# Whole-row selection passes, a logits chunk behind the transposes and a mean factor by ScalarE in a top-p graph kernel

**Trace summary.** The page is one execution under the profiler, slowest core; times in us unless marked ns, Lnnn a source line. Parts: engine busy times, 40 slices in busy tenths (PEclk is TensorE's granted clock), DMA queues, the critical chain, the costliest instruction groups (busy, mean ns, idle before and its releaser), DMA issues.

```text
span 1910.8 us, 37016 instructions
## 1 busy us (share of the span) xinstructions
PE 1571.2 (82%) x11874; PEld 1368.0 (72%) x11874; DVE 1634.7 (86%) x3626; ACT 1296.0 (68%) x1162; POOL 1276.7 (67%) x2323
## 2 busy tenths in 40 slices
PE   6658888889488889889499889888888888988864
PEld 2447777777477777778458778777777777887764
DVE  6489988988898888887657999999999999999977
ACT  5758777777377777776157677777767667777723
POOL 2477777777457777776006777777777777777753
PEclk9879999999799999999799999999999999999987
DMA  2322222222122222222001422222222222322221
GB/s 62 89 86 86 74 78 73 84 79 84 53 75 73 84 79 84 84 84 70 21 1 38 146 84 87 82 72 73 79 78 87 82 81 87 90 83 74 75 71 45
DMA packets 158450, 144.04 MB, mean 75 GB/s; under 512 B 16752, under 2 KB 157168, under 8 KB 158192
## 3 DMA queue, kind: packets, MB, share of 16 engines
q1 hardware_dynamic: 158192, 141.17, 25.1%
HBM read 139.00 MB, written 2.10 MB: 74 GB/s over the span
## 4 chain that ended last, share of the span: by engine, by line
POOLq 34%; DVE 23%; issue 19%; PE 10%; DVEq 6%; ACT 2%; DMA 2%; POOL 2%; ACTq 1%; SPq 0%
POOLq L205 31%; DVE e L552 7%; DVE cand L570 5%; DVE win L567 5%; PE pv L947 3%; PE sacc L911 3%; DVEq L633 2%; DMA s_ring<-in_adj_t 2%; DVE cand L591 1%; DVEq L611 1%; PE aux L933 1%; PE sacc L871 1%; DVE top L582 1%; ACT junk L429 1%; ACTq L423 1%
## 5 line engine op out<-in xcount | busy, mean ns | idle before, releaser
L447 ACT ACTIVATE pt<-aux 128x512 f32<-128x512 f32 x512 | 286.3, 595 | 333.0 <-PE aux L933 309.1
L421 ACT ACTIVATE junk<-e,stats 128x4096 uint8<-128x4096 f32 x128 | 474.7, 3709 | 30.9 <-POOL stats L253 26.5
L933 PE MATMUL aux<-ident,e 128*128 128x128 f32 x2048 | 322.4, 285 | 119.1 <-ACT pt L447 77.7
L412 ACT ACTIVATE e<-e,stats 128x4096 f32<-128x4096 f32 x64 | 237.4, 3710 | 183.0 <-DVE e L552 182.6
L570 DVE MAX8 cand<-win 128x8 f32<-128x256 f32 x1040 | 352.8, 411 | 9.5
L933 PEld LDWEIGHTS aux<-ident,e 128*128 128x128 f32 x2048 | 249.1, 147 | 137.0 <-ACT pt L447 76.3
L567 DVE SCALAR_TENSOR_TENSOR win<-e,stats 128x2048 f32<-128x2048 f32 x128 | 301.5, 2355 | 47.9 <-POOL stats L331 37.0
L947 PE MATMUL pv<-xaE,pt 128*128 128x129 f32 x2048 | 285.6, 285 | 55.8 <-DVE hE L702 55.8
L947 PE MATMUL pv<-hE,pt 128*128 128x129 f32 x2048 | 285.3, 284 | 51.1 <-DVE xaE L698 51.1
L911 PE MATMUL sacc<-hE,s_ring 128*128 128x129 f32 x2048 | 290.1, 281 | 39.6 <-DVE xf L714 33.4
L947 PEld LDWEIGHTS pv<-xaE,pt 128*128 128x128 f32 x2048 | 263.3, 200 | 64.5 <-DVE hE L702 62.5
(11 more groups left out here) (176 smaller groups left out, 2100.4 us busy)
## 6 DMA issues: line engine op xcount, KB each, us to landing
s_ring<-in_adj_t SPq DMA_DIRECT2D x1024, 128.0 KB, 2.1
e<-in_x SPq DMA_DIRECT2D x4, 512.0 KB, 6.0
out<-e SPq DMA_DIRECT2D x8, 256.0 KB, 2.3
win<-in_u_t SPq DMA_DIRECT2D x4, 64.0 KB, 1.9
ident<-in_ident SPq DMA_DIRECT2D x1, 64.0 KB, 5.8
w<-in_w_tt SPq DMA_DIRECT2D x1, 64.0 KB, 3.5
k_hi<-in_gain SPq DMA_DIRECT2D x1, 64.0 KB, 9.2
k_hi<-in_shift SPq DMA_DIRECT2D x1, 64.0 KB, 5.3
```

The costliest lines, as they stand in the source:

```text
L421: a_(junk[:], ring(s, t)[:], ACT.Sign, bias=m[f"t{n}"][:, v:v + 1], scale=-1.0, accum_out=m[f"g{n}"][:, v:v + 1]).then_inc((g0_ready, g1_r ...
L447: a_(pt[idx % NPT][:], aux[i % 2][:], ACT.Copy).then_inc(tiles_copied, 1)
L933: last = tr(aux[q % 2][:, P * m:P * (m + 1)], buf[:, P * t:P * (t + 1)], ident[:])
```

**Starting point.**

| what | value |
|---|---|
| time, median of 3 | 1915.88 us |
| profiled execution: its time / its span | 1912.65 / 1910.8 us |
| PE busy | 1571.2 us, 82% |
| DVE busy | 1634.7 us, 86% |
| ACT busy | 1296.0 us, 68% |
| POOL busy | 1276.7 us, 67% |
| chain that ended last, by engine | POOLq 34%, DVE 23%, issue 19%, PE 10% |
| DVE mask pass, 128x4096 (L726) | 65 times, mean 4484 ns |
| DVE first pass of a window, 128x2048 (L567) | 128 times, mean 2355 ns |
| DVE logits evacuation, 128x1024 (L552) | 256 times, means 1283 and 1224 ns |
| ACT pass over 128x4096 (L412, L421, L429) | mean 3.71 us |

**Computes.**

```python
def _top_p_attention(X, W1, W2, W3):          # TOP_P = 0.9, N = 4096, D = 128
    logits = (X @ W1.T @ W2.T) @ (X @ W3.T).T
    probs = softmax(logits)
    # keep the largest entries of a row until their sum reaches 0.9
    ...
    A = probs * mask
    return A / jnp.maximum(A.sum(-1, keepdims=True), 1e-12)

h = relu(layernorm(x))
R = adj + I;  R = R / R.sum(-1, keepdims=True)
Z = 0;  Xf = Xa = h
for n in range(2):
    A = _top_p_attention(Xa, W1, W2, W3)
    Xf = R @ Xf
    Xa = A @ Xa
    Z = Z + Xf @ U1[n].T + Xa @ U2[n].T
return x + layernorm(h + Z) * ln_g + ln_b
```

**Change tried.** The window's first pass takes all 4096 columns in one instruction (`WC`), so `win` is twice as large. To make room, the ring of transposed blocks goes from 6 to 5 and that of adjacency blocks from 5 to 4, and small buffers are merged. In `evacuate` each chunk gets its own minimum without a drain behind it; the minima are joined by a small reduction (`lowest`). In `first_threshold` two POOL operations go, and ACT takes the exponential in their place. PE puts logits chunks between the first transposes. The window search has fewer instructions and drains.

```diff
-    NPT = 6
+    NPT = 5
-    AB = 5
+    AB = 4
-    WC = 2048
+    WC = 4096
...
@@ first_threshold (POOL)
-                pool.wait_ge(max_ready, s * T + t + 1)
-                op(ts(a, m["negm"], mu_row[:, t:t + 1], MU_MIN, ALU.add, ALU.max))
-                op(tt(a, INV_E, a, ALU.pow))
                 pool.wait_ge(z_ready, s * T + t + 1)
-                op(ts(a, z, a, None, ALU.mult))
+                op(ts(a, z, m["over"], MOST, ALU.mult, ALU.min))
...
@@ exp (ACT)
+                a_(m["over"][:, v:v + 1], m["negm"][:, v:v + 1], ACT.Exp, bias=mu_row[:, t:t + 1], scale=-1.0)
...
@@ evacuate (DVE)
+                v_.tensor_scalar(ring(s, 2 * pr + v)[:, CH * c:CH * (c + 1)], lg[n % 2][:], -LS, None, ALU.mult, ALU.min,
+                                 accum_out=mx[:, i:i + 1]).then_inc(logits_read, 1)
+                if i == NCH:
                     dve.drain()
+                    lowest(pr, 0)
+
+            def lowest(pr, v):
+
+                v_.tensor_reduce(stat[pr % 3]["negm"][:, v:v + 1], mx[:, NCH * v:NCH * (v + 1)], AX.X, ALU.min
+                                 ).then_inc(max_ready, 1)
...
@@ attended (DVE)
                 op(v_.reciprocal(inv, z3[:, :, D]))
+                if pr + 3 < PAIRS:
+                    lowest(pr + 3, 1)
...
@@ window_search (DVE): LH - d once, one masked product for both tiles
-                for v in tiles:
-                    c = slice(NTOP * v, NTOP * v + w)
-                    v_.scalar_tensor_tensor(wn[:, c], pre[:, c], d[:, v:v + 1], top[:, c], ALU.is_le, ALU.mult)
-                dve.drain()
+                op(v_.scalar_tensor_tensor(by_two(wn, w)[:, a:b], by_two(pre, w)[:, a:b], 0.0, by_two(top, w)[:, a:b],
+                                           ALU.is_le, ALU.mult))
...
@@ slot (PE)
                     transposed(0, 1)
-                    propagated(3)
-                    transposed(2)
-                    propagated(2)
-                    transposed(3)
                     propagated(1)
                     logits(s, p + 1, 2)
-                    propagated(1)
+                    transposed(2)
                     logits(s, p + 1, 3)
-                    logits(s, p + 1, 4)
-                    propagated(1)
-                    logits(s, p + 1, 5)
-                    logits(s, p + 1, 6)
-                    logits(s, p + 1, 7)
+                    transposed(3)
+                    for n in range(4, 2 * NCH):
+                        logits(s, p + 1, n)
+                        propagated(1)
+                    propagated(TAIL_RX - 5)
```

More of the change, by code:

```diff
@@ L48, in top_p_graph_mix @@
     ZROOT = (2.0 / LNR) ** 0.5
-    MU_MIN = math.log(N) - 60.0
+    MOST = 1e25
     EPS_COLLAPSE = 1.0 + 2.0 ** -22
@@ L71, in top_p_graph_mix @@
         ident = sb("ident", [P, P])
-        ones = sb("ones", [P, NTOP])
+        ones = sb("ones", [P, 1])
         w12, w3 = sb("w12", [P, P]), sb("w3", [P, P])
@@ L83, in top_p_graph_mix @@
         mx = sb("mx", [P, 2 * NCH])
-        lh = sb("lh", [P, 2 * NWC])
         cand = sb("cand", [P, 2 * NSEG * 8])
@@ L87, in top_p_graph_mix @@
         pre = sb("pre", [P, 2 * NTOP])
-        wn = sb("wn", [P, 2 * NTOP])
-        sm = sb("sm", [P, 64])
+        wn = pre
+        sm = sb("sm", [P, 44])
+        lh = sm[:, 42:42 + 2 * NWC]
         flags = [sb(f"flag{i}", [P, 32]) for i in range(2)]
         flags_i = [sb(f"flag_i{i}", [P, 2], i32) for i in range(2)]
-        cst = sb("cst", [P, 16])
-        STATS = ("negm", "z", "f", "g0", "g1", "hi", "d", "t0", "t1", "sig", "slope", "bend", "l0", "rd", "mid", "gap",
+        cst = sb("cst", [P, 8])
+        STATS = ("negm", "over", "z", "f", "g0", "g1", "hi", "d", "t0", "t1", "sig", "slope", "bend", "l0", "rd", "mid", "gap",
                  "sq", "rise", "rt", "rest", "step", "a", "b", "c")
@@ L208, in _ @@
             tt, ts = g_.tensor_tensor, g_.tensor_scalar
-            for c, val in enumerate((-0.5, 2.718281828459045, math.exp(-Z10 * ZROOT), LNR, 0.5, -1.0, math.exp(-1.0))):
+            for c, val in enumerate((-0.5, 2.718281828459045, math.exp(-Z10 * ZROOT), LNR, 0.5, -1.0)):
                 g_.memset(cst[:, c:c + 1], val)
             pool.drain()
-            NEGH, EULER, KROOT, SMALL, HALF, NEG1, INV_E = (cst[:, c:c + 1] for c in range(7))
+            NEGH, EULER, KROOT, SMALL, HALF, NEG1 = (cst[:, c:c + 1] for c in range(6))
             def rstd(n):
@@ L520, in split @@
                 dve.wait_ge(mean_logits, s + 1)
-                v_.tensor_scalar(mu_row[:], sacc[:, 0:T], LS, math.log(N), ALU.mult, ALU.add).then_inc(mean_read, 1)
+                v_.tensor_scalar(mu_row[:], sacc[:, 0:T], -LS, -math.log(N), ALU.mult, ALU.add).then_inc(mean_read, 1)
                 dve.drain()
@@ L537, in projected, with evacuate @@
                 last.then_inc(proj_read, 1)
[L539 to L554, removed]
+            def evacuate(s, pr, i):
+                v, c = divmod(i, NCH)
+                gt = s * T + 2 * pr + v
+                n = gt * NCH + c
+                if gt >= RING:
+                    dve.wait_ge(tiles_transposed, 8 * (gt - RING) + 2 * (c + 1))
+                dve.wait_ge(logits_ready, n + 1)
+                v_.tensor_scalar(ring(s, 2 * pr + v)[:, CH * c:CH * (c + 1)], lg[n % 2][:], -LS, None, ALU.mult, ALU.min,
+                                 accum_out=mx[:, i:i + 1]).then_inc(logits_read, 1)
+                if i == NCH:
                     dve.drain()
+                    lowest(pr, 0)
+            def lowest(pr, v):
+                v_.tensor_reduce(stat[pr % 3]["negm"][:, v:v + 1], mx[:, NCH * v:NCH * (v + 1)], AX.X, ALU.min
+                                 ).then_inc(max_ready, 1)
             c3 = cand[:].rearrange("p (v s m) -> p v s m", v=2, m=8)
@@ L571, in window, with by_two @@
                     dve.drain()
+            def by_two(buf, w):
+                return buf[:].rearrange("p (v c) -> p v c", v=2)[:, :, 0:w]
             def window_search(s, k, tiles):
@@ L584, in window_search @@
                     if r == 0:
-                        v_.tensor_tensor(A1[:, a:b], LH[:, a:b], d[:, a:b], ALU.is_le)
+                        v_.tensor_tensor(A1[:, a:b], LH[:, a:b], d[:, a:b], ALU.subtract)
                     if r == 1:
-                        v_.scalar_tensor_tensor(V8[:, a:b], A1[:, a:b], 4.0, V8[:, a:b], ALU.mult, ALU.add)
+                        v_.tensor_scalar(A2[:, a:b], A1[:, a:b], 0.0, 4.0, ALU.is_le, ALU.mult)
+                    if r == 2:
+                        v_.tensor_tensor(V8[:, a:b], V8[:, a:b], A2[:, a:b], ALU.add)
                     if r < ROUNDS[s] - 1:
@@ L594, in window_search @@
                     c = slice(NTOP * v, NTOP * v + w)
-                    v_.tensor_tensor_scan(pre[:, c], ones[:, 0:w], top[:, c], LH[:, v:v + 1], ALU.mult, ALU.subtract)
+                    v_.tensor_tensor_scan(pre[:, c], ones[:].broadcast_to([P, w]), top[:, c], A1[:, v:v + 1], ALU.mult, ALU.subtract)
                 dve.drain()
-                for v in tiles:
-                    c = slice(NTOP * v, NTOP * v + w)
-                    v_.scalar_tensor_tensor(wn[:, c], pre[:, c], d[:, v:v + 1], top[:, c], ALU.is_le, ALU.mult)
-                dve.drain()
-                op(v_.tensor_reduce(TC[:, a:b], wn[:].rearrange("p (v c) -> p v c", v=2)[:, a:b, 0:w], AX.X, ALU.max))
-                op(v_.tensor_tensor(OK[:, a:b], TC[:, a:b], V8[:, a:b], ALU.is_ge))
+                op(v_.scalar_tensor_tensor(by_two(wn, w)[:, a:b], by_two(pre, w)[:, a:b], 0.0, by_two(top, w)[:, a:b],
+                                           ALU.is_le, ALU.mult))
+                op(v_.tensor_reduce(TC[:, a:b], by_two(wn, w)[:, a:b], AX.X, ALU.max))
+                v_.tensor_tensor(OK[:, a:b], TC[:, a:b], V8[:, a:b], ALU.is_ge)
             def all_rows(i):
@@ L620, in settled @@
                 window_search(s, pr % 3, tiles)
+                dve.drain()
                 v_.tensor_tensor(TS[:, c], OK[:, c], TC[:, c], ALU.mult)
@@ L731, in slot @@
                 if p + 1 < PAIRS and (s, p) != (1, 0):
-                    evacuate(s, p + 1, 0)
-                    evacuate(s, p + 1, 1)
+                    for i in range(2 * NCH):
+                        evacuate(s, p + 1, i)
+                    if p < 2:
+                        dve.drain()
+                        lowest(p + 1, 1)
                 if (s, p) == (1, -1):
                     for c in range(CHUNKS):
-                        evacuate(s, 1, c // NCH, [c % NCH])
+                        evacuate(s, 1, c)
+                        if c == CHUNKS - 1:
+                            dve.drain()
+                            lowest(1, 1)
                         projected(c)
@@ L874, in chunk_read @@
             def chunk_read(idx):
[L876 to L880, removed]
+                pe.wait_ge(logits_read, idx + 1)
             def logits(s, pr, i):
```

**Predicted.** POOL's loop was taken to bound the kernel: 52.55 - 1.2 + 2.2 = 53.5 us, less up to 0.7 us, so 8 to 25 us more over 28 pairs, some 8 us given back: 1921 us, range 1868 to 1938 us.

**Outcome.** About level: a run takes 0.27% more time than it did.

The kernel takes 1922.2 us (median, 1920.77 to 1922.76) against 1916.61 us before (median of nine runs, 1913.55 to 1918.97): ratio 1.0027, 95% interval 1.0017 to 1.0037. It is slower by a small amount that stands clear of noise. The profiled execution took 1922.0 us, its span is 1920.2 us.

The account below looks back on a forecast made before the run.

Parts of the forecast that it names:

- POOL's loop would set the end: Loop from `hi` over POOL's first threshold, four ACT passes and POOL's tail, 52.55 us a pair, bounds once DVE is relieved.
- the hold grows by 2.2 us while 1.2 us of operations go: POOL's first threshold: held 2.2 us more by DVE's window pass of about 4.5 us, while two operations, 1.2 us, go.
- this net of 1.0 us goes into the loop whole: POOL's loop, `hi` to `hi`: 52.55 us less 1.2 plus 2.2 comes to 53.5 us a pair.
- the second threshold falls into a mask that has begun: POOL's second threshold, beside DVE's mask: takes up to 0.7 us off the loop of a pair.
- a pair gets 0.3 to 0.9 us longer: Period of a pair, set by POOL's loop: 0.3 to 0.9 us longer, over some 28 pairs 8 to 25 us.
- the ends of the steps and the search give back some 8 us: Ends of both steps and the search, outside the 28 pairs: some 8 us shorter in all.
- DVE's wait for a logits chunk goes: DVE, first step: its wait of about 3 us goes, part of some 5 us a pair of relief.
- PE and the rings have slack: PE and the shorter rings: have slack; no time was put on them.
- The other side: POOL's first threshold not held by the longer pass: 28 pairs give 34 us or more, about 1880 us; faster, chance 0.40.

**Why the prediction was right, and where it was not.**

The main cause of the measured outcome, about 6 us more: the period of a pair is set by a loop that runs from the write of `hi` over POOL's first threshold, four passes of ACT and POOL's tail back to `hi`. The change lengthens the first threshold by 1.0 us in the first step and 1.2 us in the second, although it has two operations less. Its window pass of 4096 columns holds a POOL operation for 4.50 us, where the pass of 2048 held one for 2.73 us. Only a part of this reaches the period, 0.36 and 0.34 us, since ACT's first count had started 0.5 and 0.9 us behind the threshold's end before, and starts at once now. Three runs show the cause. The long pass put into the kernel before, with the shorter rings that make room for it, took 1958.6 us, 41 us more than the 1917.9 us beside it. With the passes of 2048 columns put back into the changed kernel it took 1912.5 us. With 1.0 us of POOL operations more ahead of `hi` it took 1950.7 us, 0.9 us more a pair.

The 41 us and the 6 us differ, as the rest of the change is worth some 36 us on top of the long pass. Most of that is in the threshold: with the two operations that the change takes out, the first threshold took 8.9 and 9.1 us in the two steps, with the whole change 7.9 us in both.

- That POOL's loop would set the end: right. DVE waits for `hi` in 29 windows after the change and in 3 before. The run with 1.0 us more on POOL shows that POOL has no slack.
- That the hold grows by 2.2 us while 1.2 us of operations go: right, a net of 1.0 us was forecast and the first threshold itself went from 6.9 to 7.9 us in the first step, from 6.7 to 7.9 us in the second. The Trainium skill, "SBUF — State Buffer", section "SBUF: two separate sides", says that VectorE and GpSimd share one pair of SBUF ports, which a VectorE operation with two SBUF inputs holds for its whole length against a GpSimd operation that reads SBUF. The trace agrees: 4.50 us of POOL beside 4.49 us of DVE, and POOL operations of 0.2 to 0.7 us beside the logits evacuation, which reads PSUM.
- That this net of 1.0 us goes into the loop whole: mis-sized. The forecast took the 7.45 us from the start of the threshold to ACT's first count as POOL's. Before the change 0.4 us of them in the pair that the forecast was read from, and on average 0.5 us in the first step and 0.9 us in the second, lay behind the threshold's end; in that pair ACT was still at a copy of transposes that PE had given late. The longer threshold first filled this gap (0.03 us is left). So the stretch from the threshold to the first count grew by 0.6 and 0.4 us only.
- That the second threshold falls into a mask that has begun, for up to 0.7 us less: right in kind, 0.2 us in the first step and nothing in the second (the stretch from behind the fourth ACT pass to `hi` went from 25.29 to 25.11 us, and from 25.55 to 25.61).
- That a pair gets 0.3 to 0.9 us longer, 8 to 25 us in all: at the low end, mostly for the first of these two reasons. It was 0.36 us in the first step and 0.34 us in the second. Over both steps the distances between writes of `hi` add up to 10.1 us, less 1.6 us in the pair with a second search.
- That the ends of the steps and the search give back some 8 us: mis-sized. In the profiled executions the stretch ahead of the first `hi` grew by 1.1 us, the one behind the last fell by 0.3 us, the one between the steps stayed, and the second search gave back its 1.6 us: 0.8 us in all. That the forecast of 1921 us stands so near the measured 1922.2 us is luck in part: the lengthening and the give-back were both taken too large, and their errors cancel. The spans differ by 9.4 us where the medians differ by 5.6 us, so the terms are not known better than to some 4 us.
- That DVE's wait for a logits chunk goes, and DVE gains 5 us a pair in the first step: wrong. That wait was 50.3 us in 51 times before and 75.2 us in 46 after, in the first step alone 37.4 and 55.0 us. ACT, held 4.9 us at its first count by the late threshold, copies the transposes late. It is held a second time: DVE's masks, which now come earlier in POOL's order, hold two operations of the second threshold (4.30 and 4.43 us in one pair; before they held two operations behind it, 4.43 and 4.48 us), and ACT's last count waits 4.8 us for it, 73.5 us in 27 times in all against 3.4 us before. PE waited 196.0 us for the copies (77.7 us before) and reached the moved chunk about 4 us behind the end of the masks. What DVE gained went there and into its wait for `hi`. With the first threshold held once (two short passes and a wider gap between them) both waits fell again, to 112.2 us for the copies and 51.9 us for the chunks. The sum did not hang on this, since POOL's loop was the longer one.
- That PE and the rings have slack: right for the rings, 1909.8 us with them put back against 1912.5 us without, both with two short passes. For PE it is half right. With two short passes in the changed kernel PE stands up to 4.3 us before a logits chunk.
- The other side, about 1880 us if POOL were not held by the longer pass: it did not come, since the pass started within 0.2 us of the threshold and held it. Nor is such a time near. Of the long pass the whole price is 10 us in the changed kernel, for two reasons. In the first step two short passes hold the threshold twice, 2.37 and 2.45 us, so that it takes 8.0 us all the same. In the second step they hold it once and it takes some 5.6 us, but the period stays at 53.2 us, as POOL then waits for ACT's exponentials and these for DVE's evacuation. With a wider gap between the two passes, so that the hold came once in the first step too, the period of that step fell to 51.3 us; the 1.3 us more of DVE work made that of the second 54.3 us, and the whole 1928.3 us. The second loop, through DVE, PE and ACT, so lies close under POOL's in the second step. An estimate: the long pass spares DVE 0.6 us a pair (busy 1618.3 to 1598.4 us over 32 pairs), which puts this loop at about 52.6 us in the changed kernel, against 53.2 us.

Left open: which part of the second step's order binds when POOL has slack. There PE's early wait, its lower clock and DVE's own work change places from pair to pair (periods of 50.6 to 54.9 us with two short passes), and of these only DVE's work was tested. Nor do the traces show where all of the 10 us lie: with two short passes the ten runs took 1905.96 to 1919.66 us, the shorter ones at a higher granted clock (0.936 and 0.927 at the two ends), and only the longest has a trace. The nine runs of the changed kernel lie within 2.0 us. The rest of the change, without the long pass, is worth little: 0.9976 (0.9959 to 0.9993) with two short passes.

**What to carry to other kernels.**

Merging two passes of VectorE over SBUF with two inputs into one saved VectorE 0.3 us a tile here, and raised the time for which a small operation of GpSimd stood behind it from 2.7 to 4.5 us. Look at what GpSimd does when that pass starts, above all where both engines are released by the same write: here the pass and the threshold that ACT waits for started within 0.2 us of each other. Before an engine with many waits is relieved, add up the loops of the others, for here GpSimd's loop took over at once. When a loop is added up from a timeline, ask at each step what really released the next instruction: here 0.5 to 0.9 us of POOL's loop was a wait for something else, and a longer threshold cost so much less.

**What the runs showed of the hardware that was not expected.**

Two short passes were no better for POOL than one long one when POOL started together with the first: the gap of 2.9 us between them didn't hold the rest of a threshold of 3.7 us of operations, so the second pass held an operation for 2.45 us again. In the second step POOL started 1.2 us ahead of the first pass in the pair shown; one pass held it for 2.44 us, and what was left of the threshold ended ahead of the second pass.

A PE that had stood 4.32 us before a logits chunk, with a granted clock of 1.00 in that stretch, ran its first two matmuls at 0.39 us. Then the clock fell to its lower level, 1.2 GHz (0.50 from 1516 to 1517 us), with single matmuls at 0.63 us, although PE was busy again, and it was back at 1.00 some 4 us after PE had started.
